# Expert weights turned in earlier phases, the second router rewritten, the first router's chain changed

### What does this kernel compute?

```python
h = _layernorm(x) * (1 + ca) + sa
x = x + ga * _L0_attn_ref(h, ...)                 # causal attention, 16 heads
h = _layernorm(x) * (1 + cb) + sb
x = x + gb * _L0_ffn_ref(h, ...)                  # 8 experts, top 1, capacity 320, gelu
mod = (_silu(L1_c) @ L1_wmod).reshape(...)        # sa, ca, ga, sb, cb, gb of layer 1
h = _layernorm(x) * (1 + ca) + sa
x = x + ga * _L1_attn_ref(h, ...)                 # the "mix" phase
h = _layernorm(x) * (1 + cb) + sb
scores = h @ gate_w.T                             # 8 experts, top 2
h1 = silu(einsum('th,efh->etf', x, w1)) * einsum('th,efh->etf', x, w3)
y = einsum('etf,ehf->eth', h1, w2)                # weighted by mult, summed
x = x + gb * y
```

### What does the change do?

A weight matrix half of 512 columns (a "half", 48 in all) is turned by four transposes into one PSUM bank and copied once. Raw weights are now loaded while experts 0 and mix run. 12 halves are turned at the end of experts 0, 12 at the start of mix, 16 in the loop that ends mix (one per token tile), and 8 remain in router 1. Buffers are laid over each other to make room. Both routers compute the logits directly as 128 tokens by 8 experts and normalise three quarters of the tokens before the first turn. Router 0 inverts in one matmul per tile, starts after half of the position table, and leaves 5 steps on the gates to experts 0. Router 1 picks by maxima over all tokens at once, handles both choices in one instruction where it can, and issues the first two gathers itself. What concerns slot weights and row numbers moves into experts 1.

```diff
+def raw_of(k, e):
+    if e < 4:
+        return k.flat1[:, 3072 * (4 + e):3072 * (5 + e)]
+    if e in (5, 6):
+        return k.flat1[:, 3072 * (e + 1):3072 * (e + 2)]
+    return k.rot_t[:, :, :, :].rearrange("p i s n -> p (i s n)")[:, 0:3072]
+def load_raw(sp, k, a, e):
+    raw = raw_of(k, e)
+    for m, w in enumerate((a.L1_ffn_w1, a.L1_ffn_w3)):
+        sp.dma_start(raw[:, 1024 * m:1024 * (m + 1)].rearrange("p (f d) -> p f d", f=F1 // P),
+                     w[e, :, :].rearrange("(f p) d -> p f d", p=P)).then_inc(k.raw_in[e], 16)
+    sp.dma_start(raw[:, 2048:3072].rearrange("p (t f) -> p t f", t=KH),
+                 a.L1_ffn_w2[e, :, :].rearrange("(t p) f -> p t f", p=P)).then_inc(k.raw_in[e], 16)
+def half_of(k, n):
+    return k.flat1[:, 512 * n:512 * (n + 1)]
+def turn_half(nc, k, bank, n):
+    e, m, half = n // 6, n // 2 % 3, n % 2
+    raw = raw_of(k, e)
+    for j in range(4):
+        if m < 2:
+            src = 1024 * m + D * j + P * half
+        else:
+            src = 2048 + F1 * (j % 2) + P * (2 * half + j // 2)
+        last = nc.tensor.transpose(bank[:, P * j:P * (j + 1)], raw[:, src:src + P], k.ident[:, :])
+    return last
+BY_DVE0 = 6
+IN_TAIL, AT_START, REST = 12, 24, 40
...
-            def logit(q):
+            def logits(q):
                 pe.wait_ge(hT_ready, 2 * q + 2)
-                if q >= 1:
-                    pe.wait_ge(lT_ready, q)
+                for i in range(TQ):
+                    for t in range(KH):
+                        last = nc.tensor.matmul(plog[:, TQ * q + i, :], hT[:, q % 2, t, P * i:P * (i + 1)], gT[:, t, :],
+                                                start=(t == 0), stop=(t == KH - 1))
+                last.then_inc(log_done, 1)
+            def mod_rows(n):
                 for t in range(KH):
-                    last = nc.tensor.matmul(plT[0:E, :], gT[:, t, :], hT[:, q % 2, t, :],
-                                            start=(t == 0), stop=(t == KH - 1))
-                last.then_inc(lT_done, 1)
-            def turn_logit(q):
-                pe.wait_ge(lT_ready, q + 1)
-                for i in range(TQ):
-                    last = nc.tensor.transpose(plog[:, TQ * q + i, :], lT[0:E, q % 2, P * i:P * (i + 1)],
-                                               k.ident[0:E, 0:E])
-                last.then_inc(log_done, 1)
+                    last = nc.tensor.matmul(tp[n // 2][n % 2][:, :], k.mod[:, 1, GB, P * t:P * (t + 1)],
+                                            wmod[:, t, QC * n:QC * (n + 1)], start=(t == 0), stop=(t == KH - 1))
+                last.then_inc(rows_done, 1)
...
+                    logits(q - 1)
+            logits(NC - 1)
             pe.wait_ge(wmod_in, 16)
-            pe.wait_ge(hT_ready, 2 * NC)
-            for n in range(3):
-                for t in range(KH):
-                    last = nc.tensor.matmul(tp[n // 2][n % 2][:, :], k.mod[:, 1, GB, P * t:P * (t + 1)],
-                                            wmod[:, t, QC * n:QC * (n + 1)], start=(t == 0), stop=(t == KH - 1))
-                last.then_inc(rows_done, 1)
+            mod_rows(0)
...
+            mod_rows(1)
+            mod_rows(2)
+            def invert(out, c0, c1, i):
+                return nc.tensor.matmul(out, at_pos[:, i, :], code[:, i, c0:c1, :].rearrange("p c b -> p (c b)"),
+                                        start=(i == 0), stop=(i == NT - 1))
+            for i in range(NT):
+                if i % (NT // 2) == 0:
+                    pe.wait_ge(pos_ready, i // (NT // 2) + 1)
+                last = invert(pinv[:, :, :, :].rearrange("p c e r -> p (c e r)"), 0, 2, i)
+            last.then_inc(tok_done, 1)
             pe.wait_ge(code_ready, 1)
-            invert(2, 5).then_inc(weight_done, 1)
+            for i in range(NT):
+                last = invert(pinv_w[:, 0:3 * NS0], 2, 5, i)
+            last.then_inc(weight_done, 1)
...
+            for q in range(3):
+                ln_normal(nc, act, k, q, bias_ready, norm_ready)
+            turned(0)
+            ln_normal(nc, act, k, 3, bias_ready, norm_ready)
+            for q in range(1, NC):
+                turned(q)
...
-            tt(at_pos[:, :, :], bcast(iota_pos[:, :], NT), last_bcast(pos[:, :], P), ALU.is_equal).then_inc(pos_ready, 1)
-            step(nc.vector.tensor_copy(w_part[:, 0, :], weight[:, :]))
-            step(tt(w_left[:, 0, :], weight[:, :], w_part[:, 0, :], ALU.subtract))
+            for half in range(2):
+                some = slice(NT // 2 * half, NT // 2 * (half + 1))
+                tt(at_pos[:, some, :], bcast(iota_pos[:, :], NT // 2), last_bcast(pos[:, some], P),
+                   ALU.is_equal).then_inc(pos_ready, 1)
...
+                if e >= 4:
+                    load_raw(sp, k, a, e - 4)
...
+            for n in range(IN_TAIL):
+                if n % 6 == 0:
+                    pe.wait_ge(k.raw_in[n // 6], 48)
+                if n >= 6:
+                    pe.wait_ge(k.w_dve if n % 2 else k.w_act, (n - 6) // 2 + 1)
+                turn_half(nc, k, ring[n % 6], n).then_inc(k.w_done, 1)
...
+            for n in range(0, IN_TAIL, 2):
+                act.wait_ge(k.w_done, n + 1)
+                nc.scalar.copy(half_of(k, n), ring[n % 6][:, :]).then_inc(k.w_act, 1)
...
+            for n in range(REST, REST + 2):
+                turn_half(nc, k, ring[n % 2], n).then_inc(k.w_done, 1)
...
+            for n in range(REST + 2, HALVES):
+                if n == 6 * (E - 1):
+                    pe.wait_ge(k.raw_in[E - 1], 48)
+                pe.wait_ge(k.w_act, n - 1 - BY_DVE0)
+                turn_half(nc, k, ring[n % 2], n).then_inc(k.w_done, 1)
+            pe.wait_ge(k.w_act, HALVES - BY_DVE0)
...
-            for i in range(NT):
-                last = nc.vector.max(top[:, i, :], logits[:, i, :])
+            step(nc.vector.tensor_copy(lg[:, :, :], plog[:, :, :]))
+            for j in range(2):
+                s = lg if j == 0 else rest
+                step(nc.vector.reduce_max(top[:, j, :], s[:, :, :], AX.X))
+                step(tt(pri[:, :, :], s[:, :, :], last_bcast(top[:, j, :], E), ALU.is_equal))
+                step(tt(pri[:, :, :], pri[:, :, :], bcast(desc[:, :], NT), ALU.mult))
+                step(nc.vector.reduce_max(best[:, :], pri[:, :, :], AX.X))
+                step(tt(oh[:, j, :, :], bcast(desc[:, :], NT), last_bcast(best[:, :], E), ALU.is_equal))
+                if j == 0:
+                    step(stt(rest[:, :, :], oh[:, 0, :, :], NEG, lg[:, :, :], ALU.mult, ALU.add))
+            tt(chosen[:, :, :], oh[:, 0, :, :], oh[:, 1, :, :], ALU.add).then_inc(chosen_ready, 1)
+            for j in range(2):
+                last = tt(k.delta[:, j, :, :], lg[:, :, :], last_bcast(top[:, j, :], E), ALU.subtract)
             step(last)
-            for i in range(NT):
-                last = nc.vector.max_index(top_i[:, i, :], top[:, i, :], logits[:, i, :])
...
+            step(tt(at_blk[:, :, :, :].rearrange("p j i b -> p (j i) b"), bcast(iota_b[:, :], 2 * NT),
+                    last_bcast(blk_of[:, :], NB), ALU.is_equal))
+            flat4 = "p j i b -> p (j i) b"
+            step(ts(code_of[:, :, :, 0, :].rearrange(flat4), at_blk[:, :, :, :].rearrange(flat4), tok1[:, 0:1], None, ALU.mult))
+            tt(code_of[:, :, :, 1, :].rearrange(flat4), at_blk[:, :, :, :].rearrange(flat4), last_bcast(iota_hi[:, :], NB),
+               ALU.mult).then_inc(code_ready, 1)
+            for j in range(2):
+                tt(k.at_pos[:, j, :, :], bcast(iota_pos[:, :], NT), last_bcast(pos[:, NT * j:NT * (j + 1)], BLK),
+                   ALU.is_equal).then_inc(pos_ready, 1)
...
+            step(nc.vector.tensor_copy(inv[:, :], pinv[:, 0:NB]))
+            step(stt(k.slot1[:, :], pinv[:, NB:2 * NB], float(P), inv[:, :], ALU.mult, ALU.add))
+            ts(k.tok_of[:, :], k.slot1[:, :], -1.0, 0.0, ALU.add, ALU.max).then_inc(tok_ready, 1)
...
+            for b in range(2):
+                gather_row1(nc, k, b)
...
+            sp.wait_ge(trig_ready, NT)
+            load_raw(sp, k, a, 4)
+            sp.wait_ge(A_done, 1)
+            load_raw(sp, k, a, 5)
+            load_raw(sp, k, a, 6)
+            sp.wait_ge(k.w_done, 30)
+            load_raw(sp, k, a, 7)
...
+            for n in range(IN_TAIL, AT_START):
+                if n % 6 == 0:
+                    pe.wait_ge(k.raw_in[n // 6], 48)
+                if n >= IN_TAIL + 2:
+                    pe.wait_ge(k.w_act, n - 1 - BY_DVE0)
+                turn_half(nc, k, ring[n % 2], n).then_inc(k.w_done, 1)
...
+                n = AT_START + i
+                if n % 6 == 0:
+                    pe.wait_ge(k.raw_in[n // 6], 48)
+                if i >= 2:
+                    pe.wait_ge(k.w_act, n - 1 - BY_DVE0)
+                turn_half(nc, k, ring[n % 2], n).then_inc(k.w_done, 1)
...
-            slot_weights()
             transpose_rows(0, 0)
             body(0, 0, True, head=True)
             body(0, 1, True)
```

(188 more changed lines are left out.)

396 lines of the change are left out of this document (106 added, 290 removed).

### Where does the old version spend its time?

One profiled execution on the slowest core, in us unless ns is written; L12 is line 12 of the kernel. 1 busy time (PEld: TensorE's weight loads), 2 busy tenths in 40 slices (PEclk: granted clock), 3 DMA queues, 4 the chain that ended last, 5 costly groups with the idle time before them and its releaser, 6 DMA issues. The chain is left out here.

```text
span 1137.8 us, 24938 instructions
## 1 busy us (share of the span) xinstructions
PE 983.3 (86%) x9971; PEld 644.0 (57%) x9975; DVE 643.7 (57%) x1703; ACT 524.7 (46%) x820; POOL 303.9 (27%) x350
## 2 busy tenths in 40 slices
PE   7789999999999999866799999187766799999994
PEld 4324334544444444442477777164535699999993
DVE  5588999998899796655200000575748433333330
ACT  4425567778766867643112222273055433333330
POOL 2101411011100111310334331346510145544542
PEclk9889999999999999989699999688887799999997
DMA  5880000000000000029235452300076422233233
GB/s 187 180 158 2 3 2 3 2 3 3 3 2 2 3 2 2 3 85 360 66 101 162 125 149 46 86 1 0 1 241 217 148 47 47 46 48 49 46 46 92
DMA packets 61739, 78.81 MB, mean 69 GB/s; under 512 B 12096, under 2 KB 52928, under 8 KB 61200
## 3 DMA queue, kind: packets, MB, share of 16 engines
q1 hardware_dynamic: 48576, 59.44, 17.6%
q0 software_dynamic: 12544, 17.57, 8.7%
q10 hardware_dynamic: 528, 0.52, 0.1%
HBM read 58.12 MB, written 21.36 MB: 70 GB/s over the span
## 5 line engine op out<-in xcount | busy, mean ns | idle before, releaser
L594 ACT ACTIVATE k_prob<-f_s 128x1024 f32<-128x1024 f32 (+3 forms) x320 | 270.2, 897 | 119.0 <-PE f_s L432 118.4
L654 DVE TENSOR_REDUCE k_mpart<-f_r 128x1 f32<-128x512 f32 x384 | 250.6, 685 | 33.8 <-PE f_r L375 31.5
L375 PE MATMUL f_r<-k_ks,k_qs 112*32 112x512 bf16 (+3 forms) x2560 | 210.9, 356 | 20.8 <-DMA k_qs<-q_dram 8.0
L432 PE MATMUL f_s<-k_qs,k_ks 114*32 114x512 bf16 (+3 forms) x2560 | 173.7, 349 | 1.9 <-ACT k_prob L594 1.3
L850 POOL TENSOR_SCALAR_AFFINE_SELECT k_prob<-k_prob 128x256 f32<-128x256 f32 x128 | 51.5, 409 | 380.1 <-ACT k_prob L594 378.9
L448 PE MATMUL f_o<-k_prob,k_vaug 128*32 128x512 f32 (+3 forms) x1280 | 145.8, 529 | 1.5 <-POOL k_prob L850 1.4
L375 PEld LDWEIGHTS f_r<-k_ks,k_qs 112*32 112x32 bf16 x2560 | 69.4, 95 | 136.2 <-DVE k_mpart L654 56.6
L651 DVE CUSTOM_DVE_ANT_0 k_unread<-f_r,k_causal 128x128 bf16<-128x128 f32 (+3 forms) x256 | 121.2, 484 | 17.0 <-PE f_r L375 15.8
L432 PEld LDWEIGHTS f_s<-k_qs,k_ks 114*32 114x32 bf16 x2560 | 64.6, 97 | 78.8 <-issue 27.3
L2182 DVE TENSOR_TENSOR mid<-silu_g,e_u 128x512 f32<-128x512 f32 x39 | 26.8, 688 | 126.5 <-PE e_u L2087 126.5
L1283 DVE SCALAR_TENSOR_TENSOR outr<-p_o,k_w,k_mod 128x256 f32<-128x256 f32 x16 | 7.7, 484 | 137.5 <-PE p_o L1235 137.5
(11 more groups left out here) (366 smaller groups left out, 1313.3 us busy)
## 6 DMA issues: line engine op xcount, KB each, us to landing
r_raw<-in_L_ffn_w_dram SPq DMA_DIRECT2D x24, 512.0 KB, 5.8
k_wi<-in_L_ffn_wi_dram SPq DMA_DIRECT2D x8, 1024.0 KB, 5.8
k_wo_e<-in_L_ffn_wo_dram SPq DMA_DIRECT2D x8, 1024.0 KB, 9.5
k_qs<-q_dram SPq DMA_DIRECT2D x6, 768.0 KB, 9.8
sum<-k_x SPq DMA_DIRECT2D x8, 512.0 KB, 6.9
q_dram<-k_room SPq DMA_DIRECT2D x12, 256.0 KB, 9.1
h_rows<-k_h SPq DMA_DIRECT2D x4, 512.0 KB, 6.8
k_rot_t<-in_rot_t_dram SPq DMA_DIRECT2D x1, 2048.0 KB, 14.5
```

Source lines behind the costliest of these rows:

```text
L375: last = nc.tensor.matmul(dst[32 * j:32 * (j + 1), :], qs[0:KROWS, c, GH * g + hs, q0:q0 + 32], ks[0:KROWS, QC * ck:QC * ck + w], start=Tr ...
L432: last = nc.tensor.matmul(sc[h % 2][32 * j:32 * (j + 1), i, off:QC], ks[0:KALL, k0:k0 + 32], qs[0:KALL, c, GH * g + 2 * pair + i, off:QC], ...
L594: nc.scalar.activation(prob[:, u % 2, 2 * pair:2 * pair + 2, off:QC], sc[h % 2][:, :, off:QC], ACT.Exp, scale=HD ** -0.5).then_inc(e_done, 1)
L654: nc.vector.reduce_max(mpart[:, s % 2, hs, t, ck:ck + 1], bank(r)[:, 0:w], AX.X).then_inc(ring_used[r % RING], 1)
```

### How long did it take before?

| stretch, us from the start | what runs | PE busy, us | DVE busy, us | ACT busy, us | granted clock | DMA share |
|---|---|---|---|---|---|---|
| 498 to 552 | router 0 | 31.01 | 29.44 | 16.48 | 0.75 | 0.79 |
| 552 to 695 | experts 0 | 135.12 | 9.76 | 32.06 | 0.96 | 0.43 |
| 695 to 785 | end of experts 0, mix | 60.92 | 47.32 | 39.09 | 0.83 | 0.13 |
| 785 to 858 | end of mix, start of router 1 | 47.68 | 41.80 | 21.12 | 0.81 | 0.29 |
| 858 to 900 | rest of router 1 | 26.90 | 30.74 | 21.96 | 0.76 | 0.72 |
| 900 to 1120 | experts 1 | 217.25 | 72.79 | 79.93 | 0.99 | 0.28 |

### What was expected?

Two chains of small dependent steps between phases with TensorE full were taken as the bound; 32 us from the second router plus 11 from the first, minus 9 given back, made 34 less: 1111 us, range 1098 to 1124.

### Faster or slower?

New time over old: 0.983, so faster.

The changed kernel takes 1125.07 us (median of 4, 1119.80 to 1126.37) against 1143.23 us for the kernel before on the same chip; the ratio is 0.983, with a 95% interval from 0.9804 to 0.9856. That is 18 us less where 34 were forecast, and 1 us above the stated range.

The account below looks back on a forecast made before the run.

Parts of the forecast that it names:

- The chain after the second router's logits: Second router, VectorE's chain once the weight turns leave: first product 26 us after the logits instead of 49, 23 less.
- The logits: Wait for the logits in both routers: about 4 of 6.96 us go in the first, 8 to 9 of 11.46 in the second.
- The end of the first router: Gate steps ending VectorE's phase at 552.45 leave the first router; with the weights' wait, about 3 us less.
- The shorter inversion and earlier ranks: First router: the shorter inversion and earlier ranks give 4 us.
- What is given back: 9 us lost: last mix loop 4, end of experts 0 and start of mix 2, slot weights and row numbers 3.
- the slot weights inside experts 1: Slot weights and row numbers moved inside experts 1 cost 3 us.
- The strongest way to a slower kernel: Early halves run alone, at low clock and uncovered: 40 cost 72 us against 43 gained, 1174 us; slower given 0.03.

### Why was the prediction right in direction and too large in size?

**Main cause.** The change makes the kernel faster because the turning of the second experts' weights no longer stands between the second router's logits and its experts: from the copy of the logits to the first product of experts 1 it takes 27.6 us instead of 48.9. It gains 18 us and not 34 mainly because the new, direct form of the logits (128 tokens by 8 experts at a time, instead of 8 experts by 512 tokens turned back afterwards) runs at half clock. TensorE is busy for 17 us in each router with a granted clock of 0.50, and the logits of a quarter of the tokens take 3.42 us. With the old form put back in both routers and all else as changed, the clock was 1.00 throughout the logits, they came 5.3 us earlier in each router, and the kernel took 1112.39 us, against 1125.07 (11.5 us less from the start of the first router on).

**The chain after the second router's logits, right.** The forecast was 26 us from logits to first product, reasoned from the same chain of the first router; it measured 27.6. That the weight turns held this path, and that VectorE's chain takes over when they leave, is what the trace shows. The close total is partly luck, as its two parts missed in opposite directions: the list of rows to gather was ready 19.7 us after the logits where 21 were estimated, and from there to the first product it took 7.9 us where 5 were.

**The logits, the step that failed.** The forecast was that the logits come 4 us earlier in the first router and 8 to 9 in the second, by the direct form, by earlier normalising and, in the second, by the weight turns that leave. Measured: 4.0 us lost and 0.8 gained. The earlier normalising came: VectorE's last step of it ends 12.3 us after the start of each router, where it was 15.3 in the first and 15.4 in the second. But VectorE's wait for the logits behind that grew from 6.96 and 11.46 us to 13.92 and 13.98. The forecast put no price on TensorE's time for the direct form, nor on the clock that it would be granted. A quarter of direct logits is 16 instructions, each with 128 weight columns to load for 8 columns of output; at 1.00 they take 1.85 us, about as long as the old form's 1.88 without its turn back of 0.41, so at full clock TensorE needs no longer for the form. With unread products of 512 columns added around the direct logits, which brought the clock to 1.00, 16 took 1.85 us. That rules out that the form takes 3.42 us of its own. With the old form back, the logits came only 1.3 us (first router) and 6.0 us (second) earlier than before; whether the direct form at full clock, without added work, would give the rest of the forecast 12 to 13, no run shows.

The old form did not raise the clock where it was put back: the clock rose in the transposes ahead of the first logits, and stayed. In one execution of the direct form it rose at the same place and was back at 0.50 after the logits of the second quarter. So the runs show that the direct form by itself did not keep the clock; why it did not stays open.

The Trainium skill, "TensorE: Matmul & The Clock Gate", under "LDWEIGHTS (loading the stationary operand)", gives a load of P columns P / 1.2 ns; for 128 columns that is an estimate of 107 ns, or 1.7 us for 16. The trace agrees at a clock of 1.00 (1.85 us for 16 loads with their matmuls); at 0.50 the same 16 took 3.42 us, and there the measurement decides.

With the added products the granted clock of the logits was 1.00; in the changed kernel 17 us of unbroken TensorE work left it at 0.50, and in one execution it fell from 1.00 to 0.50 during such work. The Trainium skill, "TensorE: Matmul & The Clock Gate", says in its Part 1, under "What's actually happening", that "the default state is throttled, and activity releases the throttle". The run with the added products agrees with it; the 17 us at 0.50 do not, and there the measurement decides.

**The end of the first router, a term that was not there.** The forecast gave 3 us to the gate steps that leave the end of VectorE's phase. GpSimd's six row gathers ended at 552.63 us in the kernel before and VectorE's last gate step at 552.45, so either alone held the phase, and removing one gave nothing: from the token list (the rows to gather) to the first work of experts 0 it took 11.25 us before and 11.21 after. VectorE now ends 6.8 us earlier from the router's start, and experts 0 starts 0.8 earlier. With three of the six gathers issued in the next phase, the time from the token list to experts 0 fell to 7.20 us.

**The shorter inversion and earlier ranks, right.** 4 us were forecast. From the logits to the token list it took 544.06 - 525.12 = 18.9 us before and 547.64 - 533.42 = 14.2 after, so 4.7. The late logits spent nearly all of it.

**What is given back, partly too high.** The forecast charged 6 us to the turns at the end of experts 0, at the start of mix and in its last loop; the stretch from the start of experts 0 to the second router grew by 1.3. That overcharge of 4.7 us hid as much of the miss at the logits. The last loop takes 1.30 us per tile with its turn (812.50 to 813.80), not 1.5: a tile's row is 1.03 us long, but the next row starts 0.87 us after it (812.50 to 813.37), so a row's length counts an overlap with the next one. The loop grew from 21.2 to 22.2 us, not by 4. The 24 halves turned outside the loop fit into waits: mix's first transposes of tokens come 239.4 us after the start of router 0, where it was 239.7. The 3 us for the slot weights inside experts 1 measured 3.9, part of it the first two products, which took 3.78 and 3.01 us instead of 3.23 and 2.45.

**The strongest way to a slower kernel did not occur.** It had 40 turned halves run uncovered at half clock. At the end of experts 0 and in mix's last loop they ran at a clock of 1.00, at the start of mix at 0.82.

### What carries over to other kernels?

Before an operation on a critical chain is given another form, price it at the clock that the new form will be granted, not only by the steps it saves: what the engine did in that stretch also set its rate. When one engine's last work in a phase is taken away, look whether another engine ends at the same moment; a tie at a barrier gives nothing until both are shortened. A row's length in the trace can overlap the next row, so the pace of a loop is read from start to start.

### What was not expected of the hardware?

Granted clock and busy share came apart. Direct logits with their transposes kept TensorE busy for 17.00 of 17.00 us at a clock of 0.50; with eleven products of 512 columns added per router, three ahead of the transposes and eight between the logits, it was 1.00, which shortened the 16 instructions from 3.42 to 1.85 us, so that in the first router more work ended 1.5 us sooner.
